# Cross-attention with a routed FFN: order of waits, loads and vector work around TensorE's stream

### What is the reference?

```python
def attention(q, k, v, mask, ...):           # no softmax
    Q, K, V = heads(q @ wq.T + bq), heads(k @ wk.T + bk), heads(v @ wv.T + bv)
    score = einsum("bhqd,bhkd->bhqk", Q, K) / dk
    attn = where(mask, -inf, score)
    o = merge(einsum("bhqk,bhkd->bhqd", attn, V)) @ wo.T + bo
    return layernorm(q + o) * ln_g + ln_b

def ffn(h):                                  # top-1 of 8 experts
    route = softmax(h @ router_w + router_b)
    e = argmax(route)
    a, g = split(h @ w1[e])
    return (silu(a) * g @ w2[e]) * max(route)

x = x + attention(layernorm(x), ctx, ctx, mask)
x = x + ffn(layernorm(x))
```

### Which lines change?

Each part moves a wait, a load or a piece of work; the arithmetic stays the same.

- Loads: the first context comes in two transfers (4 of 11 blocks, then 7), the second context is asked for ahead of the first x and the first rest. TensorE runs 8 products of zeros instead of 12 before its first Gram product.
- VectorE: `shift_x(2)`, `count_x(3)` and `shift_x(3)` stand behind the first `take_parts`; the mask flags of the third group are read after `choose(2)`; `product(4)` stands ahead of `place(4)`.
- Extra tiles: TensorE and ScalarE go from fixed to extra tiles without a break, and ScalarE asks for the extra weights four tiles ahead.
- End: SyncE waits for the written outputs instead of GpSimd, which reads whether more tiles follow before its last scatter.

```diff
-            load_ctx(0)
+            sp.dma_start(ctx_sb[:, 0, 0:FIRST_PART * CW], ...).then_inc(ctx_begun, 16)      # FIRST_PART = 4
+            sp.dma_start(ctx_sb[:, 0, FIRST_PART * CW:FULL * CW], ...).then_inc(ctx_in[0], 16)
+            load_ctx(1)
             load_x(0)
             load_rest(0)
-            load_ctx(1)
             load_x(1)
...
+            def all_written(tiles):
+                for n in range(OUTS):
+                    sp.wait_ge(out_written[n], 16 * ((tiles - n + OUTS - 1) // OUTS))
...
                 for n in range(EXTRA, EXTRA_MAX):
                     load_extra(n)
+                all_written(TILES_MAX)
+            all_written(TILES)
...
-            for t in range(TILES):
+            for t in range(TILES - 1):
                 scatter(t)
-            all_written(TILES)
-            with more_tiles(pool):
+            all_done = none_left(pool)
+            scatter(TILES - 1)
+            with pool.If(all_done < 1):
                 for t in range(TILES, TILES_MAX):
                     scatter(t)
-                all_written(TILES_MAX)
...
-            for t in range(E, FIXED):
+            for t in range(E, FIXED - 4):
                 silu(t)
...
+            for t in range(FIXED - 4, TILES):
+                silu(t)
+                if t + 1 < TILES:
+                    keep_h2T(t + 1)
+                if t + 2 < TILES:
+                    normalise(t + 2)
+                if t + 4 < TILES:
+                    load_extra_weights(t + 4 - FIXED)
...
-            extra_tiles(FIXED, TILES)
...
             count_x(2)
-            shift_x(2)
-            count_x(3)
-            shift_x(3)
             v.wait_ge(wz_done, 1)
...
             take_parts(0)
+            shift_x(2)
             take_parts(1)
+            count_x(3)
+            shift_x(3)
             take_u(0)
...
-            note_masks(FIRST[1], FIRST[3])
+            note_masks(FIRST[1], FIRST[2])
...
             choose(2)
+            note_masks(FIRST[2], FIRST[3])
             place(2)
...
             choose(4)
+            product(4)
             place(4)
             finish(2)
-            product(4)
...
-            stay_busy(bank_c, 12)
-            gram_of(0)
+            stay_busy(bank_c, 8)
+            gram_of(0, 0, FIRST_PART)
+            gram_of(0, FIRST_PART)
             gram_of(1)
+            gram_of(2, 0, 3)
             xT_of(0)
-            gram_of(2, 0, 6)
+            gram_of(2, 3, 8)
             router_mean()
-            gram_of(2, 6)
+            gram_of(2, 8)
...
             for t in range(E + 1, FIXED):
-                tile(t, FIXED, fixed)
+                tile(t, TILES, fixed)
...
-            h2T_of(FIXED)
             for t in range(FIXED, TILES):
                 tile(t, TILES, expert_of)
```

More of the change, by code:

```diff
@@ L79, in build @@
     BLANK = 3
+    FIRST_PART = 4
     MASKS = 4
@@ L207, in build @@
         ctx_in = [sem(f"ctx_in{s}") for s in range(RING)]
+        ctx_begun = sem("ctx_begun")
         mask_in = [sem(f"mask_in{n}") for n in range(MASKS)]
@@ L242, in build, with none_left @@
         TILES, TILES_MAX = FIXED + EXTRA, FIXED + EXTRA_MAX
+        def none_left(engine):
+            engine.wait_ge(table_ready, 1)
+            return engine.value_load(experts_i[0:1, WORDS:WORDS + 1], min_val=0, max_val=1)
         def more_tiles(engine):
-            engine.wait_ge(table_ready, 1)
-            all_done = engine.value_load(experts_i[0:1, WORDS:WORDS + 1], min_val=0, max_val=1)
-            return engine.If(all_done < 1)
+            return engine.If(none_left(engine) < 1)
         def own(h):
@@ L288, in load_weights @@
                 sp.dma_start(w2_sb[:, e, :], w2[e]).then_inc(w2_in[e], 16)
-            load_ctx(0)
+            sp.dma_start(ctx_sb[:, 0, 0:FIRST_PART * CW], ctx_rows[0][:, 0:FIRST_PART * CW]).then_inc(ctx_begun, 16)
+            sp.dma_start(ctx_sb[:, 0, FIRST_PART * CW:FULL * CW], ctx_rows[0][:, FIRST_PART * CW:FULL * CW]).then_inc(ctx_in[0], 16)
+            load_ctx(1)
             load_x(0)
             load_rest(0)
-            load_ctx(1)
             load_x(1)
@@ L427, in scatter @@
                                         oob_is_err=False).then_inc(out_written[t % OUTS], 16)
-            def all_written(tiles):
-                for n in range(OUTS):
-                    pool.wait_ge(out_written[n], 16 * ((tiles - n + OUTS - 1) // OUTS))
             root_r(0)
@@ L1080, in gram_of @@
                 rows_of = ctx_sb[:, b % RING, :].rearrange("p (c d) -> p c d", d=CW)
-                if start == 0:
+                if b == 0 and start == 0:
+                    pe.wait_ge(ctx_begun, 16)
+                elif start == 0 or (b == 0 and start == FIRST_PART):
                     pe.wait_ge(ctx_in[b % RING], 16 * (b // RING + 1))
```

### What did one profiled run look like?

One profiled execution on the slowest core, in us unless ns is written; L12 is line 12 of the kernel. 1 busy time (PEld: TensorE's weight loads), 2 busy tenths in 40 slices (PEclk: granted clock), 3 DMA queues, 4 the chain that ended last, 5 costly groups with the idle time before them and its releaser, 6 DMA issues. The chain is left out here.

```text
span 148.6 us, 3215 instructions
## 1 busy us (share of the span) xinstructions
PE 127.4 (86%) x1082; PEld 119.6 (80%) x1082; DVE 78.7 (53%) x350; ACT 64.8 (44%) x206; POOL 54.9 (37%) x83
## 2 busy tenths in 40 slices
PE   6989976999999987997995989979999999939800
PEld 2689956999999977896994879969999999929700
DVE  6434532754788628776325886774379343322300
ACT  3046372572959293333737644451343533332100
POOL 4044051000341383277603306737772523420420
PEclk9999999999999999999999999999999999999995
DMA  4999999998679999999624100101620200071000
GB/s 144 343 357 376 311 327 285 388 383 319 259 242 260 409 415 353 280 355 388 266 74 117 29 2 14 35 14 29 159 75 18 71 22 18 7 234 71 18 18 4
DMA packets 11548, 27.83 MB, mean 187 GB/s; under 512 B 1829, under 2 KB 5321, under 8 KB 11528
## 3 DMA queue, kind: packets, MB, share of 16 engines
q1 hardware_dynamic: 8856, 23.23, 46.4%
q10 hardware_dynamic: 1328, 2.67, 5.1%
q0 software_dynamic: 1344, 1.67, 3.8%
HBM read 24.27 MB, written 3.65 MB: 188 GB/s over the span
## 5 line engine op out<-in xcount | busy, mean ns | idle before, releaser
L1086 PE MATMUL bank_g<-ctx_sb 128*128 128x129 f32 x352 | 46.3, 278 | 0.5 <-DMA ctx_sb<-ctx_rows 0.5
L1086 PEld LDWEIGHTS bank_g<-ctx_sb 128*128 128x128 f32 x352 | 42.3, 191 | 0.9 <-DMA ctx_sb<-ctx_rows 0.7
L1221 PE MATMUL bank_g<-h2T,w_sb 128*128 128x128 f32 x288 | 37.2, 276 | 3.2 <-DMA w_sb<-w 1.7
L1221 PEld LDWEIGHTS bank_g<-h2T,w_sb 128*128 128x128 f32 x288 | 34.8, 192 | 3.9 <-issue 2.2
L966 DVE TENSOR_TENSOR actT<-gate_s,bank_g 128x512 f32<-128x512 f32 x18 | 12.3, 685 | 20.5 <-PE bank_g L1221 11.7
L425 POOL DMA_INDIRECT out<-out_sb,slots x16 | 15.6, 976 | 20.4 <-DVE out_sb L975 18.6
L417 POOL DMA_INDIRECT token_rows<-rows,place_i x16 | 16.8, 1049 | 16.7 <-DVE place_i L898 13.4
L583 ACT ACTIVATE gate_s<-bank_g 128x512 f32<-128x512 f32 x18 | 10.7, 595 | 27.7 <-PE bank_g L1221 27.7
L401 POOL TENSOR_SCALAR r_var<-sq_sum 100x4 f32<-100x4 f32 (+1 forms) x5 | 1.0, 199 | 25.1 <-ACT square L544 25.0
L1233 PE MATMUL bank_c<-w_sb,actT 128*128 128x128 f32 (+1 forms) x72 | 9.7, 278 | 0.2 <-issue 0.2
L475 ACT ACTIVATE xln<-x_sb,x_nb,x_rstd 100x128 f32<-100x128 f32 x16 | 6.6, 483 | 7.1 <-DVE x_nb L738 7.1
(11 more groups left out here) (173 smaller groups left out, 198.6 us busy)
## 6 DMA issues: line engine op xcount, KB each, us to landing
ctx_sb<-ctx_rows SPq DMA_DIRECT2D x16, 709.5 KB, 14.8
w_sb<-w SPq DMA_DIRECT2D x8, 512.0 KB, 17.8
mask_sb<-mask SPq DMA_DIRECT2D x8, 282.0 KB
w_sb<-w SPq DMA_DIRECT2D x8, 256.0 KB, 17.0
token_rows<-slots ACTq DMA_DIRECT2D x1, 1584.0 KB, 19.9
slots<-token_rows SPq DMA_DIRECT2D x18, 66.0 KB, 2.0
w_sb<-w ACTq DMA_DIRECT2D x2, 512.0 KB, 3.9
x_sb<-x SPq DMA_DIRECT2D x4, 200.0 KB
```

Of the source, the lines that this page charges most:

```text
L1086: pe.matmul(to, rows_of[:, c, 0:D], rows_of[:, c, :], start=(c == 0), stop=False)
L1221: last = pe.matmul(bank_g[part][:, c * P:(c + 1) * P], w1_sb[:, t % E, at:at + P], h2T[:, t % 2, :], start=True, stop=True)
```

### How fast was the old version?

| what | us |
|---|---|
| median of 3 executions (lowest to highest) | 152.92 (151.42 to 152.96) |
| the profiled execution's own time | 150.47 |
| its span, first to last instruction | 148.6 |
| TensorE's matmuls, busy | 127.4 (86%) |
| VectorE, busy | 78.7 (53%) |
| ScalarE, busy | 64.8 (44%) |
| GpSimd, busy | 54.9 (37%) |

### Faster or slower?

New time over old: 0.935, so faster.

| | before | after |
|---|---|---|
| median of the executions (lowest to highest), us | 152.17 (150.89 to 152.96) | 143.28 (141.64 to 147.57) |
| ratio, 95% interval | | 0.935 (0.920 to 0.950) |
| profiled execution's own time, us | 150.47 | 143.93 |
| its span, us | 148.6 | 142.2 |

An execution more than 1.5% above the fastest of its kernel, as the profiled one after is, is left out of every ratio here, and where too few others remained only medians are given.

The account below looks back on a forecast made before the run. TensorE's list, busy 86% of the span, was taken to set the end; its gaps gave -4.5 - 2.3 + 0.5 - 0.5 = -6.8 us, taken as 6.1 for partly returning waits, so 146.8 us, range 144.5 to 149.8.

Parts of the forecast that it names:

- the sum: Whole kernel: lifted VectorE waits 4.5, extra tiles 2.3, start 0.5 lost, end 0.5; 6.8 us gained, taken as 6.1.
- The end: From the last scatter to the span's close: less left to do after the landing, perhaps 0.5 us gained.
- The extra tiles: First extra tile: TensorE's idle 0.94 us for rows and 1.66 us for weights go; 2.3 us gained net.
- the 0.3 us that reading the expert was to return: At the first extra tile: reading the expert may give back 0.3 of the 2.6 us gained.
- The fifth tile's product: Fifth tile's second half: TensorE's 1.3 us wait for a product behind `place(4)` is lifted.
- The early order: Ahead of the first tile: TensorE's 2.1 us wait at the second `part_of` and 1.6 us at one `m_of` are lifted.
- a return at the read-back: At the first tile's read-back: lifted waits partly return, so the gain of 6.8 us is taken as 6.1.
- The start: First Gram batch: an earlier first product brings nothing, since the twelfth needs the rest, expected shortly before 9.29 us.
- The 0.5 us of loss: At the start: the first x lands some 2 us after 6.16, its transposes may wait; 0.5 us lost.
- The strongest counter-case: Late first x delays router chain and read-back by 3 us; only the extra tile's gain stands against it: 153.2 us.
- the small returns and losses: Expert reading may return 0.3 us, the start loses 0.5, and lifted waits partly return, lowering 6.8 us to 6.1.

Follow-up runs that it names:

- early order alone: The kernel before with two of VectorE's moves: statistics behind the first `take_parts`, third group's mask flags after `choose(2)`; 152.42 us against 153.33, ratio 0.977 (0.967 to 0.986).

### Why was the prediction wrong?

The prediction was 146.8 us, with 144.5 as the low end; the kernel took 143.28, from 152.17. The direction was right, the size too small, and the sum was made up of the wrong parts.

**Main cause of the gain.** Three parts of the change, the late parts, act behind the first expert tile: the extra tiles without a gap, the fifth tile's product ahead of the last placing, and the end on SyncE. In the changed kernel's trace TensorE is busy without a break from 90 to 135 us, so nothing there takes a gain back. Put alone into the kernel before, these parts gave 144.65 us against 152.30, a ratio of 0.942 (0.936 to 0.949); the whole change gave 0.935 (0.920 to 0.950). In the traces they are 3.0, 1.5 and 2.6 us, 7.1 together.

**The end was mis-sized.** The prediction said that less is left to do after the landing, perhaps 0.5 us; it was 2.5 to 2.6. GpSimd closes the program with a drain. While GpSimd itself waited for the outputs, the drain began after the last landing and took 2.86 us. With the wait on SyncE it starts with the last scatter, takes 4.47 us and ends 1.5 us after SyncE has seen the last output. With the wait moved alone, the stretch from last scatter to end fell from 7.2 to 4.7 us; with only the flag read earlier it fell to 6.6.

**The extra tiles were sized a little low**, 2.3 us against 3.0 measured: the 0.3 us that reading the expert was to return did not show. The fifth tile's product was sized 1.3 us and measured 1.5.

**The early order was taken as a gain, and none of it reached the first tile.** The step was that nearly all of the 2.1 and 1.6 us of TensorE's waits on VectorE would go and stay gone. The waits did go, but the first tile's transpose stood at 80.17 us before and 80.12 after. And with the late parts in both kernels, the early order took 144.55 us and the old order 144.65. Two floors lie between, that is, times before which TensorE cannot go on however early it arrives. The first is the landing of the fifteenth context, at 68.5 to 69.2 us in the traces that reach it early: with the early order alone TensorE waited 3.1 us for it. In the kernel before TensorE began on it at 69.57 us, so little could be gained up to there. The second is the return of the first tile's rows from HBM: in the changed kernel their read-back took 3.5 us and ScalarE stood 0.86 us for them, most of the 1 us by which TensorE was still ahead. The prediction named a return at the read-back, took 0.7 us for it, and did not look at when the last contexts land. Put alone into the kernel before, the early order gave 152.42 us against 153.33, with executions from 148.63 to 154.22; whether it gains there is not settled.

**The start came out about as foreseen, in part by luck.** The prediction said that beginning the first product earlier brings nothing, as the first batch needs the rest behind the second context. The rest came at 10.0 us, not shortly before 9.29 us, and TensorE waited 2.5 us for it; the first x was used 3.6 us later, where some 2 us were foreseen. The 0.5 us of loss does not show: in the changed kernel with its first loads and products put back as before, the ratio was 0.946 (0.940 to 0.952), because the time saved there was spent on the late context, a wait of 3.2 us instead of 0.6. The strongest counter-case, that the late first x delays the read-back by 3 us, did not occur: the read-back began at 76.1 us against 77.7 before. (Its terms, 152.92 + 3 - 2.6, give 153.3 us, not 153.2.)

**The falls of the clock were not in the sum.** The gaps were read from an execution in which the granted clock stayed at 1.00, that is 2.4 GHz, up to the last product; that one took 150.47 us, and the median of the kernel before was 152.17. Its mean granted clock was 0.989; in 18 other executions of the same kernel it was 0.956 to 0.978. In other traces the clock fell to its other level, 1.2 GHz, behind the very waits that the change lifts. With the end alone moved, the granted clock averaged 0.81 behind the 1.53 us wait for the extra weights, and the tiles took 1.5 us more than with the same waits and no fall. With the extra tiles alone changed, it fell to 0.59 behind the 2.1 us wait on VectorE, and the first tile came 1.7 us later than in the kernel before. The Trainium skill, in "TensorE: Matmul & The Clock Gate", section "HAM oscillation — how this bites in real kernels", tells of a kernel in which waits for a DMA let the clock drop, and this case's trace agrees: with the start put back, 0.65 in the 7 us around a wait of 3.2 us for a context. The changed kernel is not free of falls either: in its trace the clock averaged 0.57 from 80 to 84 us, behind the 2.2 us wait at the first tile, and the tiles took 57.4 us, against 56.7 with the three late parts alone and no fall there. What is left between 7.1 us and the measured 8.9, about 1.8 us, has the size of one fall ahead of the first tile; that it is one was not isolated.

**The account.** By the traces the 6.1 us of the sum should have been 7.1: the end and the extra tiles were 2.8 us too small, the early order 3.2 us too large, and the small returns and losses came to nothing. That errors of 3 us each way nearly cancelled was luck. The rest of the miss is the 1.8 us left open, and 0.75 us because the prediction reckoned from 152.92 us, the median known then, instead of 152.17.

### What carries over to other kernels?

A wait that is lifted counts only as far as the next floor, so look for the landing or read-back that the engine will run into, and sum from the last such floor to the end: what is saved behind it stays. Let an engine with a long closing drain not be the one that waits for the last outputs. When the profiled execution is faster than the median, ask which waits could have cost clock in the others, and price a wait with it.

### What was not expected of the hardware?

- GpSimd's drain at the end of the program took 2.857 us when it began after all outputs had landed, to the nanosecond the same in four kernels' traces, and 4.34 to 4.47 us in the four where it began with the last scatter. In the same trace of the kernel before, the other engines' closing drains took 0.007 to 0.080 us.
- The same wait cost clock in some executions and not in others. Of the four traced kernels that still had the wait of 1.5 to 1.7 us for the extra weights, two show a fall of the granted clock behind it and two don't. And the 1.6 us wait on VectorE ahead of the first tile was followed by a clock of 0.56 from 57 to 60 us with the three late parts alone, and by 1.00 in the kernel before.
- One landing hardly moved: the fifteenth context came at 68.5, 68.75 and 69.15 us in three kernels that reached it early, whether it had been asked for at 47.65 us (early order alone) or at 50.94 (changed kernel). What sets this time was not tested; from 60 to 66 us the mean busy share of the DMA engines was 1.02 to 1.04 in all three, that is, they were full.
